# First LayerNorm's statistics moved from ScalarE to VectorE, seven shared quads instead of six, and one rounding-error step moved to ScalarE

**Profiler page.** One profiled execution on the slowest core, in us unless ns is written; L12 is line 12 of the kernel. 1 busy time (PEld: TensorE's weight loads), 2 busy tenths in 40 slices (PEclk: granted clock), 3 DMA queues, 4 the chain that ended last, 5 costly groups with the idle time before them and its releaser, 6 DMA issues.

```text
span 518.5 us, 5660 instructions
## 1 busy us (share of the span) xinstructions
PE 441.4 (85%) x1728; PEld 193.9 (37%) x1728; DVE 463.9 (89%) x426; ACT 428.3 (83%) x819; POOL 421.4 (81%) x201
## 2 busy tenths in 40 slices
PE   7978878979999699978999699978999699658785
PEld 6433222422363135422363135422363135312563
DVE  6789699989998999989998999989898999999953
ACT  3589896799979997999979997999979996797532
POOL 8679899889888887889888897889888887998500
PEclk9999797997999799997999799998999899877998
DMA  8061608300660027500660026500670026400000
GB/s 241 11 121 43 162 8 221 96 1 1 162 160 24 1 48 172 126 0 1 161 166 21 1 48 166 131 0 1 163 162 22 0 47 166 113 14 6 1 21 21
DMA packets 27390, 39.29 MB, mean 76 GB/s; under 512 B 3832, under 2 KB 10072, under 8 KB 27360
## 3 DMA queue, kind: packets, MB, share of 16 engines
q1 hardware_dynamic: 25168, 38.38, 30.5%
q10 hardware_dynamic: 2192, 0.55, 0.5%
HBM read 3.27 MB, written 2.10 MB: 10 GB/s over the span
## 4 chain that ended last, share of the span: by engine, by line
ACT 31%; DVE 28%; PE 24%; issue 13%; DMA 2%; SPq 1%; POOL 1%; POOLq 0%; DVEq 0%; ACTq 0%
DVE state L1442 17%; ACT decay_ps L817 11%; DVE state L1452 6%; PE dense_ps L571 4%; PE dense_ps L578 3%; PE y_ps L489 2%; ACT L817 2%; PE dense_ps L518 2%; ACT squares L907 2%; DVE g L1460 2%; ACT L846 1%; ACT z_abs L854 1%; ACT x L823 1%; PE dense_ps L516 1%; PE y_ps L487 1%
## 5 line engine op out<-in xcount | busy, mean ns | idle before, releaser
L1442 DVE TENSOR_TENSOR_SCAN state<-decay_ps,prod 128x512 f32<-128x512 f32 x256 | 297.3, 1207 | 26.8 <-ACT decay_ps L817 19.9
L1216 POOL TENSOR_TENSOR prod<-du_rep,b_rep 128x2048 f32<-128x2048 f32 x62 | 281.5, 4542 | 17.8 <-DVE state L1442 16.6
L817 ACT ACTIVATE decay_ps<-delta_rep,a_neg 128x512 f32<-128x512 f32 x252 | 165.5, 687 | 18.6 <-DVE state L1442 16.9
L1452 DVE TENSOR_TENSOR state<-state,c_ps 128x1536 f32<-128x1536 f32 (+1 forms) x63 | 117.8, 1869 | 1.7 <-PE c_ps L473 0.4
L489 PE MATMUL y_ps<-state,gather 128*32 128x512 f32 x504 | 78.8, 701 | 8.5 <-POOL state L1247 6.6
L1247 POOL TENSOR_TENSOR state<-state,c_rep 128x512 f32<-128x512 f32 x48 | 61.3, 1277 | 0.5
L516 PE MATMUL dense_ps<-h_t,tap_t 128*128 128x512 f32 x128 | 58.4, 598 | 1.1 <-ACT h_t L891 1.1
L473 PE MATMUL c_ps<-bc,pick 64*128 64x512 f32 x64 | 33.4, 522 | 29.8 <-DVE state L1452 29.8
L473 PEld LDWEIGHTS c_ps<-bc,pick 64*128 64x128 f32 x64 | 12.5, 196 | 71.2 <-DVE state L1452 48.9
L516 PEld LDWEIGHTS dense_ps<-h_t,tap_t 128*128 128x128 f32 x128 | 23.2, 189 | 30.1 <-issue 30.1
L817 ACT ACT_TABLE_LOAD x24 | 30.8, 1283 | 0.4
(11 more groups left out here) (212 smaller groups left out, 691.7 us busy)
## 6 DMA issues: line engine op xcount, KB each, us to landing
du_rep<-z_wm SPq DMA_DIRECT2D x64, 256.0 KB, 4.5
delta_rep<-z_ln SPq DMA_DIRECT2D x64, 256.0 KB, 4.6
out_dram<-y_out SPq DMA_DIRECT2D x7, 256.0 KB, 2.2
state<-L_attn_in_proj_w_in ACTq DMA_DIRECT2D x1, 256.0 KB, 3.3
x_all<-L_attn_x_in SPq DMA_DIRECT2D x1, 256.0 KB, 3.8
state<-L_ffn_w_gate_in SPq DMA_DIRECT2D x1, 192.0 KB, 9.3
state<-L_ffn_w_up_in SPq DMA_DIRECT2D x1, 192.0 KB, 3.5
state<-L_ffn_w_down_in SPq DMA_DIRECT2D x1, 192.0 KB, 4.5
```

Source lines behind the costliest of these rows:

```text
L817: A(decay_ps[n % DECAYS][:, :], decay_ps[n % DECAYS][:, :] if spread_first else delta_rep[:, h, c, :], ACT.Exp, scale=a_neg[:, col:col + 1 ...
L1216: TT(prod[quad % 2][:, :, :], du_rep[:, h, :, :], b, ALU.mult).then_inc(prod_ready, 1)
L1442: dve.tensor_tensor_scan(state[n // BLOCKS % 2][:, n % BLOCKS, :], decay_ps[n % DECAYS][:, :], prod[n // BLOCKS % 2][:, n % BLOCKS, :], 0. ...
L1452: TT(state[quad % 2][:, mine, :], state[quad % 2][:, mine, :], c_ps[:, :].unsqueeze(1).broadcast_to([P, BLOCKS - mine.start, T]), ALU.mult ...
```

**Timings so far.**

| what | value |
|---|---|
| median of 3 runs | 520.22 us (520.02 to 520.23) |
| profiled execution, time and span | 520.37 us, 518.5 us |
| DVE, PE, ACT, POOL busy | 463.9, 441.4, 428.3, 421.4 us |
| first batch, 35 to 95 us: DVE, POOL busy | 54.26, 57.33 of 60.00 us |
| DVE waiting for a product (GpSimd) in the first batch, ending at 57.16 us | 4.33 us |
| DVE TENSOR_SCALAR z_wm in the first batch (L1426) | 1228 ns |
| ACT copy of a projection tile, each of 4 (L896) | 277 ns, and 207 ns to read the sum |
| ACT read of the sum of squares, each of 4 (L907) | 191 ns |
| ACT two small means (L901, L902) | 189 ns each |
| ACT copy of 128x512 from PSUM (L935), copy of C (L872) | 597 ns, 584 ns |
| POOL product of one state and C (L1247) | 1277 ns |
| POOL 128x4 operation that is no power (L1252) | 198 ns |

**Task.**

```python
h = x * jax.lax.rsqrt(jnp.mean(x * x, axis=-1, keepdims=True) + 1e-05) * norm_w
xs, res = jnp.split(h @ in_proj_w.T, 2, axis=-1)
u = _silu(depthwise_conv4(xs) + conv_b)                 # written out, 256 channels
delta, Bm, Cm = jnp.split(u @ x_proj_w.T, [64, 80], axis=-1)
delta = jax.nn.softplus(delta @ dt_proj_w.T + dt_proj_b)
deltaA = jnp.exp(jnp.einsum('bld,dn->bldn', delta, A))  # 16 states per channel
deltaB_u = (delta * u)[..., None] * Bm[:, :, None, :]
state = dA * state + dBu                                # scan over the 512 tokens
y = jnp.einsum('bdn,bn->bd', state, c)
attn = ((y + u * D) * _silu(res)) @ out_proj_w.T + x_copy
x = _layernorm(x + attn)
x = _layernorm(x + (silu(x @ wg.T) * (x @ wu.T)) @ wd.T)
```

**Patch.** The statistics of the first LayerNorm were two accumulating passes on ScalarE. Now ScalarE copies the projection once, and VectorE makes mean and variance with `bn_stats` and `bn_aggr` in the midst of its scans; GpSimd adds epsilon and negates the mean. Quad 3 becomes a shared quad. For the second half of the very first softplus, VectorE's one two-step operation becomes two passes on ScalarE. The orders on all engines and the assignment of PSUM banks are changed too, with some more filler matmuls (`stir`) in the last batch.

```diff
-        SHARED = [0, 1, 2, 4, 5, 6]
+        SHARED = [0, 1, 2, 3, 4, 5, 6]
...
             def take_proj(it):
                 it.wait_full(act, "proj")
-                for i in range(TILES):
-                    last = A(r1[:, i, :], it.ps("proj")[:, i * M:(i + 1) * M], ACT.Copy, accum_out=sum1[:, i:i + 1])
-                it.take(last, "proj")
-
-            def means(it):
-                it.wait_taken(act, "proj")
-                A(nm1[:, :], sum1[:, :], ACT.Copy, scale=-1.0 / M)
-                A(nmq1[:, :], sum1[:, :], ACT.Copy, scale=-ROOT / M).then_inc(mean1_ready, 1)
-
-            def squares1(it):
-                it.wait(act, mean1_ready, 1, -1, 1)
-                for i in range(TILES):
-                    last = A(squares[:, i, :], r1[:, i, :], ACT.Square, scale=ROOT, bias=nmq1[:, i:i + 1],
-                             accum_out=sq1[:, i:i + 1])
-                last.then_inc(sq1_ready, 1)
+                it.take(A(r1[:, :, :], it.ps("proj")[:, :].rearrange("p (i m) -> p i m", m=M), ACT.Copy), "proj")
...
             def steady_batch(it):          # ScalarE
                 scale_x(it)
-                exp_decays(it, 0, 1)
-                take_h(it)
-                exp_decays(it, 1, 4)
-                hold_c(it, 0)
+                exp_decays(it, 0, 3)
+                take_h(it, "h")
+                exp_decays(it, 3, 5)
                 scale_y(it)
+                hold_c(it, 0)
                 take_proj(it)
-                exp_decays(it, 4, 8)
-                means(it)
+                exp_decays(it, 5, 9)
                 hold_c(it, 1)
-                squares1(it)
-                exp_decays(it, 8, 11)
+                exp_decays(it, 9, 11)
                 silu(it, "xs", u, 0)
...
+            def second_sum():
+                act.wait_ge(z_step, 4)
+                A(z_wm[:, 1, :], z_e[:, 1, :], ACT.Copy, bias=1.0).then_inc(half_step, 1)
+
+            def second_rest():
+                act.wait_ge(half_step, 1)
+                A(z_wm[:, 1, :], z_wm[:, 1, :], ACT.Copy, bias=-1.0).then_inc(wm_ready, 1)
...
             def norm1(it):
-                it.wait(pool, sq1_ready, 1, -1, 1)
-                TT(ve1[:, :], sq1[:, :], epsm[:, :], ALU.add).then_inc(ve1_ready, 1)
+                it.wait(pool, mv1_ready, 1, -1, 1)
+                TT(ve1[:, :], mv1[:, :, 1], epsm[:, :], ALU.add)
+                TT(nm1[:, :], mv1[:, :, 0], minus[:, :], ALU.mult).then_inc(ve1_ready, 1)
...
             def first_batch(it):           # GpSimd
...
                 error(Iteration(-1), 1)
                 soften(Iteration(-1), 1)
+                scale_u(Iteration(-1), 1)
                 weigh_first(it, 1)
-                scale_u(Iteration(-1), 1)
                 multiply(it, 3)
-                low(it, 3)
                 weigh_first(it, 2)
                 multiply(it, 4)
                 multiply(it, 5)
+                low(it, 5)
+                weigh_first(it, 3)
...
-            def second_half():             # VectorE
-                dve.wait_ge(z_step, 4)
-                TS(z_wm[:, 1, :], z_e[:, 1, :], 1.0, -1.0, ALU.add, ALU.add).then_inc(wm_ready, 1)
...
+            def stats1(it):
+                it.wait_taken(dve, "proj")
+                for i in range(TILES):
+                    last = dve.bn_stats(st1[:, i, :], r1[:, i, :])
+                last.then_inc(ln1_step, 1)
+
+            def moments1(it):
+                it.wait(dve, ln1_step, 1, -1, 1)
+                for i in range(TILES):
+                    last = dve.bn_aggr(mv1[:, i, :], st1[:, i, :])
+                last.then_inc(mv1_ready, 1)
...
             def steady_batch(it):          # VectorE
-                scans(it, 0, 1)
+                scans(it, 0, 2)
                 combine(it, 1, -1)
-                scans(it, 1, 4)
+                scans(it, 2, 4)
                 weigh(it, 0)
-                scans(it, 4, 9)
+                scans(it, 4, 8)
+                stats1(it)
+                scans(it, 8, 9)
+                moments1(it)
                 weigh(it, 1)
-                scans(it, 9, 15)
+                scans(it, 9, 14)
                 weigh(it, 2)
-                scans(it, 15, 16)
+                scans(it, 14, 16)
                 weigh(it, 3)
```

More of the change, by code:

```diff
@@ L149, in mamba_swiglu_postln @@
         nm1 = sb("nm1", [P, TILES])
-        nmq1 = sb("nmq1", [P, TILES])
         nmr1 = sb("nmr1", [P, TILES])
@@ L225, in mamba_swiglu_postln @@
         head_step = sem("head_step")
+        half_step = sem("half_step")
         spread_set = sem("spread_set")
@@ L244, in mamba_swiglu_postln @@
         g_ready = sem("g_ready")
-        mean1_ready = sem("mean1_ready")
-        sq1_ready = sem("sq1_ready")
+        ln1_step = sem("ln1_step")
+        mv1_ready = sem("mv1_ready")
         shift1_ready = sem("shift1_ready")
@@ L261, in mamba_swiglu_postln @@
         JOBS = {
-            "first": ("h xs0 xs1 res0 res1 xd z0 z1 gate0 gate1 gate2 b0 b1 d0 b2 d1 b3").split(),
-            "mid": ("h proj xs0 res0 xs1 res1 xd z0 z1 x1 gate0 gate1 d0 gate2 up0 up1 d1 b0 b1 up2 b2 b3 down").split(),
+            "first": ("h xs0 res0 xs1 res1 xd gate0 z0 z1 gate1 gate2 b0 b1 d0 d1 b2 b3").split(),
+            "mid": ("h proj xs0 res0 xs1 res1 xd z0 z1 x1 gate0 gate1 d0 gate2 up0 up1 d1 b0 b1 b2 b3 up2 down").split(),
             "last": ("proj x1 gate0 gate1 up0 gate2 up1 up2 down").split(),
         }
-        BANK = {"h": 0, "xs0": 1, "proj": 0, "xs1": 2, "res0": 0, "res1": 1, "xd": 2, "z0": 0, "z1": 2,
-        "x1": 0, "gate0": 1, "up0": 1, "gate1": 0, "up1": 0, "gate2": 2, "up2": 0, "b0": 1, "b1": 0,
-        "down": 0, "b2": 1, "b3": 2, "d0": 2, "d1": 2}
+        BANK = {"h": 1, "xs0": 1, "proj": 0, "xs1": 0, "res0": 2, "res1": 1, "xd": 0, "z0": 2, "z1": 1,
+        "x1": 0, "gate0": 1, "up0": 1, "gate1": 0, "up1": 0, "gate2": 2, "up2": 1, "b0": 1, "b1": 0,
+        "down": 2, "b2": 2, "b3": 0, "d0": 2, "d1": 2}
         STIR_HEAD = {"h": 13, "xs0": 3, "du0": 4}
         STIR_TAIL = {"S": 10, "x1": 4, "gate0": 1}
-        SHARED = [0, 1, 2, 4, 5, 6]
+        SHARED = [0, 1, 2, 3, 4, 5, 6]
         HELD = sorted({quad % CHUNKS for quad in SHARED})
@@ L648, in first_batch @@
                 sum_states(it, 0)
+                job(it, "res0")
                 spread_c(it, 1)
                 job(it, "xs1")
-                job(it, "res0")
                 spread_c(it, 2)
                 job(it, "res1")
+                sum_states(it, 1)
                 job(it, "xd")
-                sum_states(it, 1)
+                job(it, "gate0")
                 job(it, "z0")
+                sum_states(it, 2)
                 job(it, "z1")
-                sum_states(it, 2)
                 spread_c(it, 3)
-                job(it, "gate0")
+                spread_c(it, 4)
                 job(it, "gate1")
                 job(it, "gate2")
-                spread_c(it, 4)
-                sum_states(it, 3)
                 job(it, "b0")
                 job(it, "b1")
+                sum_states(it, 3)
                 job(it, "d0")
+                spread_c(it, 5)
                 sum_states(it, 4)
+                spread_c(it, 6)
+                sum_states(it, 5)
+                job(it, "d1")
+                spread_c(it, 7)
                 job(it, "b2")
[L670 to L673, removed]
                 job(it, "b3")
                 sum_states(it, 6)
-                spread_c(it, 7)
             def steady_batch(it):
@@ L699, in steady_batch @@
                 job(it, "gate0")
+                stir(it, "gate1", 1)
                 spread_c(it, 4)
@@ L704, in steady_batch @@
                 sum_states(it, 4)
+                stir(it, "gate2", 1)
                 job(it, "gate2")
@@ L715, in steady_batch @@
                 job(it, "b3")
+                job(it, "up2")
                 job(it, "down")
@@ L724, in last_batch @@
                 job(it, "proj")
+                stir(it, "x1", 1)
                 spread_c(it, 1)
+                stir(it, "x1", 2)
+                stir(it, "gate0", 1)
                 sum_states(it, 0)
@@ L728, in last_batch @@
                 spread_c(it, 2)
+                stir(it, "x1", 1)
+                stir(it, "gate0", 1)
+                job(it, "x1")
                 sum_states(it, 1)
-                stir(it, "x1", 1)
-                job(it, "x1")
                 job(it, "gate0")
@@ L734, in last_batch @@
                 sum_states(it, 2)
+                sum_states(it, 3)
+                stir(it, "up0", 2)
+                job(it, "gate1")
                 spread_c(it, 4)
-                job(it, "gate1")
                 job(it, "up0")
-                sum_states(it, 3)
+                stir(it, "gate2", 1)
+                stir(it, "up1", 1)
                 job(it, "gate2")
+                stir(it, "up1", 1)
+                sum_states(it, 4)
                 spread_c(it, 5)
+                stir(it, "up1", 1)
+                stir(it, "up2", 1)
```

(143 more changed lines are left out.)

74 lines of the change are left out of this document (18 added, 56 removed).

**Estimate beforehand.** VectorE was taken to bound the steady batch, working 54.39 of 58.40 us. From 520.2 us, six batches each 1.1 us shorter took 6.6 and the last batch added 0.8: about 514.5 us, range 508.5 to 521.

**After the run.** Run time went up by 0.68%.

The changed kernel took 524.01 us (median of 5 runs, 522.91 to 525.11) against 520.22 us (5 runs, 520.02 to 521.19). The ratio is 1.0068, 95% interval 1.0053 to 1.0084: slower by 0.7%. The profiled execution took 524.01 us, with a span of 522.3 us.

What follows compares the result with a forecast made beforehand.

Steps and rivals of the forecast that it cites:

- the 1.87 us wait: Steady batch, VectorE's largest wait for a decay, just after ScalarE's statistics, silus and table load: to go almost whole.
- ScalarE's relief: Steady batch: squares, sum reads and means leave ScalarE, two copies come; 3.46 us less, so 49.8 us busy.
- VectorE's 1.32 us: Steady batch: work VectorE gains, four bn_stats taking 0.94 us and four bn_aggr 0.38 us.
- VectorE's term: Steady batch: 1.32 us of statistics less 0.55 us from the new shared quad, net 0.77 us more.
- The rival named in the prediction: Steady waits come from TensorE and GpSimd chains and stay; VectorE's and GpSimd's additions give about 526 us; slower, chance 0.15.
- The tail: The stretch after the last batch: predicted to stay as it was.
- The first batch: VectorE loses 1.23 us, but GpSimd gains 1.28 us and its product still ends the 4.33 us wait; counted as nothing.

**Why the prediction was wrong.**

The prediction was 514.5 us, by a steady period 1.1 us shorter in six batches, 0.8 us more in the last batch and nothing in the first. Measured were 524.0 us: +0.94 us in the six batches instead of -6.6, +2.26 us in the last, +0.60 us in the first with the head.

**The main cause of the measured outcome is the last batch**, 58.94 us against 56.68 us, 2.26 of the 3.8 us. VectorE works nearly without a gap there (it was idle 0.44 us of it), so what is added shows in full. 0.96 us is ScalarE's copy of C for quad 3, which the seventh shared quad needs and which was put behind an output scaling: VectorE waited 0.94 us for it, and with that copy alone moved forward the wait was gone and the stage took 57.98 us. 0.37 us is VectorE's extra busy time. The rest, some 0.9 us, is by the trace two waits (0.65 and 0.54 us) for the spread of C, which TensorE had behind filler matmuls and a projection. That part is argued, not shown. In a second kernel with the copy moved and the same code in this stage, TensorE's clock rose earlier, the projection took 1.12 us instead of 1.91, the first of the two waits was gone, and the stage took 57.29 us. With TensorE's old order put back, without the added fillers, it took 57.60 us when the copy was moved too; with the old order alone it was 60.98 us, in an execution that was the slowest of eight. So the split of the 2.26 us is good to some 0.7 us, and whether TensorE's new order gains or loses stays open.

**The step that failed** was "I expect the 1.87 us wait to go almost whole and the smaller waits to shrink", because ScalarE has less to do. The prediction had VectorE's idle time fall from 4.0 to about 2 us a batch; it was 3.84 us. With the squares and a mean simply left out of the kernel before, and nothing added to VectorE, the wait was still 1.85 us and the period fell by 0.43 us (58.31 to 57.88), not by the 1.3 us by which ScalarE's busy time fell. ScalarE writes decays into three banks and may not run further ahead than VectorE frees them; ahead of the silus it already waited 0.79 us for VectorE. The wait is made by the block that follows: four silus between two table loads, 5.1 us without a decay in the kernel before, and 0.7 us for the first decay after it, against one weighing and two scans (4.0 us) that VectorE has left when the block begins. Less work ahead of the block does not make the block shorter.

In the changed kernel that wait did shrink, to 0.67 us, but not by ScalarE's relief. With the statistics moved and the shared quads as before it was 0.81 us: VectorE's statistics, 1.0 us of work beside the block, account for the difference. With the statistics made four scans earlier than in the changed kernel it was 1.57 us. What the changed kernel won there it lost at a new wait of 0.63 us for a product of GpSimd and at the wait after the logarithm, 1.25 us instead of 0.62.

ScalarE's table loads in that block are 1.28 us each in the trace. The Trainium skill, page "ScalarE: Activation LUTs", section "What ACT_TABLE_LOAD costs", has 1283 ns for the load, which the trace bears out, and a drain of about 1380 ns beside it, of which this trace shows nothing: in the changed kernel the last decay ended at 280.75 us, the load began at 280.77 and the first silu at 282.07 us.

**What the prediction left out** was when the statistics arrive. It added VectorE's 1.32 us as work and did not ask who waits for the result. With the statistics alone moved and every order as before the period was 61.35 us, 3.0 us longer: GpSimd stood 3.89 us for the moments with a product and a weighing behind them in its queue, and VectorE's thirteenth scan waited 3.7 us in turn. With the seventh shared quad too it was 62.87 us. The change's reordering and its new banks, taken together, brought it back to 58.46 us. Among much else GpSimd now weighs quad 1 before it waits, and its wait is 1.50 us; how much of the 4.4 us each of the moves gives was not separated. The prediction counted the durations and took the reordering for neutral, where it was worth 4.4 us a batch. The Trainium skill, page "TensorE: Matmul & The Clock Gate", section "Architectural detail: the array is 16× 32×32, not 1× 128×128", calls the queues of ScalarE and VectorE strictly first in, first out, and GpSimd's too for each of its cores; the trace agrees, with the product standing behind an addition of 0.20 us that waited 3.89 us.

**The terms that were mis-sized.** ScalarE's relief was put at 3.46 us and was 1.53 us (53.20 to 51.67 us busy in a period). The prediction multiplied mean durations, but successive activations overlap, as ScalarE's timeline of the kernel before shows:

```profile
276.58 0.39 ACT L907 ACTIVATE squares<-r,nmq 128x128 f32<-128x128 f32 x1
276.87 0.19 ACT L907 ACTIVATION_READ_ACCUMULATOR squares<-r,nmq 128x1 f32 x1
276.96 0.39 ACT L907 ACTIVATE squares<-r,nmq 128x128 f32<-128x128 f32 x1
```

A square and its read take 0.38 us from start to start, not 0.39 + 0.19: 1.54 us for four, where the prediction had 2.32. VectorE's term was put at +0.77 us and was +0.22 us in a period (54.40 to 54.62), in part for the same reason: the four bn_stats delay the next scan by 0.76 us and the four bn_aggr the weighing by 0.27 us, 1.03 us where the prediction had 1.32. The other 0.26 us of the difference is not accounted for. GpSimd's +1.38 us (49.94 to 51.32) was foreseen as 1.5.

**What held.** The rival named in the prediction, that the steady waits come from chains through other engines and stay, was what happened in kind. Its number is not: its own terms (5.4 us for VectorE in seven batches, 1.28 us for GpSimd in the first) add up to 526.9 us rather than 526, and they do not match the parts. The six batches had 0.94 us where it had 4.6, the last 2.26 where it had 0.8, the first 0.60 where it had 1.3. That it came within 3 us is in part luck. The tail did not move.

**The first batch** was counted as nothing and cost 0.60 us with the head in the profiled execution. It may cost more: in the five traces with its new code it ended at 90.30 to 92.62 us (the middle one 90.76), in three with the code of before at 89.14 to 89.70 us. VectorE's 1.2 us less did not help. No run isolates the reason; the trace suggests one: ScalarE now takes the next input (`h_t`) later, TensorE waits for it 2.36 us instead of 1.12, and the granted clock falls. From 40 to 45 us, kernel before:

```profile
40.00:45.00 5.00, 5.00 (x18) 1.65 (x17) 4.45 (x4) 4.87 (x7) 5.00 (x3) 1.00 0.16 47
```

and kernel after, with 9 matmuls in place of 18 in the same busy 5.00 us:

```profile
40.00:45.00 5.00, 5.00 (x9) 2.15 (x9) 3.27 (x4) 4.96 (x7) 5.00 (x3) 0.72 0.13 36
```

**What to carry to other kernels.**

When work moves from one engine to another, ask first who waits for its result and what stands behind that wait in an in-order queue: here that made a batch 3.0 us longer, with 0.9 us of VectorE's time added. A wait at the end of a block in which a producer makes nothing (a table load and foreign work) is set by the block's length and the number of buffers, so relief ahead of the block doesn't shorten it, while other work for the consumer in its shadow is nearly free (1.0 us of statistics brought a wait of 1.87 us to 0.81). Take the cost of short instructions from start to start in the timeline, not from their mean durations.

**What the runs showed of the hardware.**

TensorE's granted clock over the last batch was 0.88, 0.88 and 0.91 in the three kernels with the added filler matmuls, and 0.78 to 0.85 in the six without them. That did not by itself make the stage shorter: with the copy of C moved forward it took 57.98 and 57.29 us with the fillers and 57.60 us without. Eight sums of states took 1.94 us at the lower level (1.2 GHz; at 470.74 us in the changed kernel, granted clock 0.50) where they take 1.06 us at the higher (2.4 GHz; at 45.72 us, granted clock 1.00). Where a drop falls differs between executions of the same code. The first batch, the same code in five kernels, ended at 90.30, 90.55, 90.76, 91.69 and 92.62 us; in the last of these the clock was 0.50 all through the 40 to 45 us stretch, and the eight matmuls of the first convolution took 6.72 us against 5.21 us in the first and 3.67 us in the kernel before. The Trainium skill, page "TensorE: Matmul & The Clock Gate", section "What's actually happening", says that the throttled state is the default and activity releases it; the clocks with and without the fillers (0.88 to 0.91 against 0.78 to 0.85) agree.
